# A graph network with attention on one core: weighed sums with the values stationary, scores in two rounds, mask and maximum in one operation

### What is the reference?

```python
def _L1_gnn_ref(h, W, adj):                       # h: [64, 128, 128]
    qkv = (h @ W).reshape(Bn, Nn, 3, H, HEAD_DIM).transpose(2, 0, 3, 1, 4)   # H = 4, HEAD_DIM = 32
    q, k, v = qkv[0], qkv[1], qkv[2]
    mask = jnp.where(adj == 0, -jnp.inf, 0.0)
    scores = jnp.einsum('bhid,bhjd->bhij', q, k) / np.sqrt(HEAD_DIM) + mask
    attn = jax.nn.softmax(scores, axis=-1)
    out = jnp.einsum('bhij,bhjd->bhid', attn, v)
    return out.transpose(0, 2, 1, 3).reshape(Bn, Nn, OUT_DIM)

x = _layernorm(x + _L0_gnn_ref(x, adj, ...), axis=-1)
x = _layernorm(x + _L1_gnn_ref(x, L1_gnn_W, adj), axis=-1)
```

### What does the change do?

The weighed sums take the values (64 columns of a head: 32 values, then ones) as the stationary operand and stream the turned exponentials. Two heads share a bank region, one in partitions 0 to 63 and one in 64 to 127. VectorE copies the 128x256 result to SBUF, and TensorE turns it back with two transposes, one slot later, before the division, which moves one slot on with all that follows it (`SLOTS` grows by one). The columns of ones are filled over the full 32 columns. The scores go into two banks, heads 0 and 1 first, heads 2 and 3 after the transposes of the exponentials. Mask addition and maximum of a head become one operation each, on negated scores, so that a minimum is taken, and the exponential has a scale of -1.

```diff
@@ -56,7 +56,7 @@
     SKIPS = Wih.shape[0]
     HEADS, HD = 4, D // 4
     EPS = 1e-5
-    MASKED = -3e38
+    MASKED = 3e38
     GB = 4
     GC = GB * T
     NG = B // GB
@@ -175,6 +175,7 @@
         prob = part(late, 2, 2)
         prob_t = part(late, 4, 2)
         y = part(late, 6, 3)
+        weighed_t = part(late, 10, 1)[:, 0].rearrange("p (n c) -> p n c", c=2 * T)
         attended = part(late, 9, 1)[:, 0].rearrange("p (n c) -> p n c", c=D)
         out_tile = part(late, 11, 3)
         stats = sb("stats", [128, 2, 2, GB, 6])
@@ -182,20 +183,20 @@
         var_eps = sb("var_eps", [128, 2, GB])
         rstd = sb("rstd", [128, 2, 2, GB])
         shift = sb("shift", [128, 2, 2, GB])
-        neg_max = sb("neg_max", [128, 2, HEADS])
+        least = sb("least", [128, 2, HEADS])
         rec = sb("rec", [128, 2, HEADS])
         HEAD = 12
-        SLOTS = HEAD + B + 7
+        SLOTS = HEAD + B + 8
         AX, H0, U, H1 = range(4)
         GATES_AT, OTHER_GATES_AT = 4, 0
-        TRANSPOSES, KQV, PROB_T, WEIGHED, SCORES = 0, 1, 2, 3, 4
+        TRANSPOSES, KQV, PROB_T, WEIGHED_T, WEIGHED, SCORES = 0, 1, 2, 3, 4, 6
         carrier = sem("carrier")
@@ -416,7 +419,10 @@
             return KQV if g else PROB_T
         def sums_at(t):
-            return KQV if t == B - 1 else WEIGHED
+            return WEIGHED + t % 2
+
+        def scores_at(h):
+            return bank[:, SCORES + h % 2, of(h // 2)]
         block = ctx.enter_context(nc.Block())
@@ -488,7 +494,7 @@
                 nc.gpsimd.tensor_tensor(lo, shaped(state[:, s.stream], s.p), hi.bitcast(F32),
                                         ALU.subtract).then_inc(state_lo_made, 1)
                 if s.p == SKIPS and pair.number == 0 and s.last and s.stream == 1:
-                    nc.gpsimd.memset(v_aug[:, :, :, :, HD:HD + 1], 1.0).then_inc(ones_made, 1)
+                    nc.gpsimd.memset(v_aug[:, :, :, :, HD:VW], 1.0).then_inc(ones_made, 1)
             pool.wait_ge(wqk_hi_made, 1)
             nc.gpsimd.tensor_tensor(wqk_lo[:], wqkv[:, 0:2 * D], wqk_hi[:].bitcast(F32), ALU.subtract).then_inc(wqk_lo_made, 1)
@@ -663,7 +669,7 @@
                     act.wait_ge(probt_made, seen(t - 1))
                     for h in range(HEADS):
                         last = nc.scalar.activation(by_head(prob[:, m])[:, h], by_head(masked[:, m])[:, h],
-                                                    ACT.Exp, bias=neg_max[:, m, h:h + 1])
+                                                    ACT.Exp, bias=least[:, m, h:h + 1], scale=-1.0)
                     last.then_inc(prob_made, 1)
                 for t in graph_at(n, 2):
                     act.wait_ge(probt_made, seen(t + 1))
@@ -694,7 +700,7 @@
                     nc.scalar.activation(k_t[:, g % 2], bank[:, KQV], ACT.Copy).then_inc(k_out, 1)
                 for g in group_at(n, 11 if n >= HEAD else 10):
                     act.wait_ge(q_made, seen(g + 1))
-                    nc.scalar.activation(q_t[:, g % 2], bank[:, queries_at(g)], ACT.Copy, scale=HD ** -0.5).then_inc(q_out, 1)
+                    nc.scalar.activation(q_t[:, g % 2], bank[:, queries_at(g)], ACT.Copy, scale=-HD ** -0.5).then_inc(q_out, 1)
             def lstm_step(s, pair):
                 if s.p < SKIPS or pair.number == 0 or s.first and s.stream == 0:
@@ -849,13 +855,13 @@
             def attention_slot(n):
                 resid_graphs = [(g, b) for g in group_at(n, 4) for b in (0, 1)] + [(g, b) for g in group_at(n, 5) for b in (2, 3)]
-                for t in graph_at(n, 4):
-                    dve.wait_ge(weighed_made, seen(t + 1))
+                for t in graph_at(n, 5):
+                    dve.wait_ge(turned_made, seen(t + 1))
                     weighed = bank[:, sums_at(t), 0:HEADS * VW].rearrange("p (h w) -> p h w", h=HEADS)
@@ -863,6 +869,11 @@
                         dve.wait_ge(resid_made, seen(g + 1))
                     stats_of(0, g, b, resid[:, g % 2])
                 for t in graph_at(n, 4):
+                    dve.wait_ge(weighed_made, seen(t + 1))
+
+                    dve.wait_ge(turned_made, seen(t - 1))
+                    nc.vector.tensor_copy(weighed_t[:, t % 2], bank[:, WEIGHED_T, 0:2 * T]).then_inc(weighed_out, 1)
+                for t in graph_at(n, 5):
                     dve.wait_ge(rec_made, seen(t + 1))
@@ -878,20 +889,18 @@
                     dve.wait_ge(scores_made, seen(t + 1))
                     dve.wait_ge(prob_made, seen(t - 1))
-                    nc.vector.tensor_tensor(by_head(masked[:, t % 2]), bank[:, SCORES:SCORES + HEADS, 0:T],
-                                            rows_of(mask[:], HEADS), ALU.add).then_inc(masked_made, 1)
-                for t in graph_at(n, 5):
+                    for h in range(HEADS):
+                        last = nc.vector.tensor_tensor_reduce(by_head(masked[:, t % 2])[:, h], scores_at(h), mask[:],
+                                                              1.0, 3.4e38, ALU.add, ALU.min, least[:, t % 2, h:h + 1])
+                    last.then_inc(max_made, 1)
+                for t in graph_at(n, 6):
                     moments_of(1, t // GB, t % GB)
                 for g, b in resid_graphs:
                     moments_of(0, g, b)
...
-                    dve.wait_ge(masked_made, seen(t + 1))
-                    nc.vector.tensor_reduce(neg_max[:, t % 2], by_head(masked[:, t % 2]), AX_X, ALU.max,
-                                            negate=True).then_inc(max_made, 1)
@@ -1068,6 +1077,14 @@
                         pe.wait_ge(setup_out, 3)
                     lstm_step(first_lstm_step(g))
+            def scores(t, heads):
+
+                g, slot = t // GB, t % GB
+                for h in heads:
+                    last = nc.tensor.matmul(scores_at(h), q_t[of(h, HD), g % 2, of(slot)], k_t[of(h, HD), g % 2, of(slot)],
+                                            start=True, stop=True)
+                return last
+
             def attention_slot(n):
                 for t in graph_at(n, 0):
                     g, slot = t // GB, t % GB
@@ -1077,11 +1094,8 @@
                         pe.wait_ge(gate_active[GATE_O], seen(ALL_STEPS))
-                    pe.wait_ge(masked_made, seen(t))
-                    for h in range(HEADS):
-                        last = nc.tensor.matmul(bank[:, SCORES + h, 0:T], q_t[of(h, HD), g % 2, of(slot)],
-                                                k_t[of(h, HD), g % 2, of(slot)], start=True, stop=True)
-                    last.then_inc(scores_made, 1)
+                    pe.wait_ge(max_made, seen(t))
+                    scores(t, (0, 1)).then_inc(half_scores_made, 1)
                 for t in graph_at(n, 2):
                     pe.wait_ge(prob_made, seen(t + 1))
@@ -1091,6 +1105,9 @@
                     for h in range(HEADS):
                         last = nc.tensor.transpose(by_head(bank[:, PROB_T])[:, h], by_head(prob[:, t % 2])[:, h], ident[:])
                     last.then_inc(probt_made, 1)
+                for t in graph_at(n, 0):
+                    pe.wait_ge(half_scores_made, seen(t + 1))
+                    scores(t, (2, 3)).then_inc(scores_made, 1)
                 for g in group_at(n, 8):
                     pe.wait_ge(x1_made, seen(g + 1))
@@ -1132,14 +1149,18 @@
                     if t % GB == 0:
                         pe.wait_ge(v_out, seen(t // GB + 1))
-                    if t == B - 1:
-                        pe.wait_ge(q_out, seen(NG))
-                    else:
-                        pe.wait_ge(attended_made, seen(t))
+                    pe.wait_ge(weighed_out, seen(t))
                     for h in range(HEADS):
-                        last = nc.tensor.matmul(bank[:, sums_at(t), of(h, VW)], by_head(prob_t[:, t % 2])[:, h],
-                                                v_aug[:, t // GB % 3, t % GB, h], start=True, stop=True)
+                        last = nc.tensor.matmul(bank[of(h % 2, VW), WEIGHED_T, of(h // 2)], v_aug[:, t // GB % 3, t % GB, h],
+                                                by_head(prob_t[:, t % 2])[:, h], start=True, stop=True)
                     last.then_inc(weighed_made, 1)
+                for t in graph_at(n, 4):
+                    pe.wait_ge(weighed_out, seen(t + 1))
+
+                    pe.wait_ge(attended_made, seen(t - 1))
+                    for half in (0, 1):
+                        last = nc.tensor.transpose(bank[:, sums_at(t), of(half)], weighed_t[:, t % 2, of(half)], ident[:])
+                    last.then_inc(turned_made, 1)
             lstm_phase(pe, lstm_step_or_two, attention_slot, PE_SLOTS_AFTER)
             for n in range(HEAD, SLOTS):
```

More of the change, by code:

```diff
@@ L260, in gnn_lstm_attention @@
         scores_made = counter("scores_made")
-        masked_made = counter("masked_made")
+        half_scores_made = counter("half_scores_made")
         max_made = counter("max_made")
@@ L266, in gnn_lstm_attention @@
         weighed_made = counter("weighed_made")
+        weighed_out = counter("weighed_out")
```

(17 more changed lines are left out.)

### Where does the old version spend its time?

One profiled execution on the slowest core, in us unless ns is written; L12 is line 12 of the kernel. 1 busy time (PEld: TensorE's weight loads), 2 busy tenths in 40 slices (PEclk: granted clock), 3 DMA queues, 4 the chain that ended last, 5 costly groups with the idle time before them and its releaser, 6 DMA issues. The chain is left out here.

```text
span 508.4 us, 10204 instructions
## 1 busy us (share of the span) xinstructions
PE 486.0 (96%) x3284; PEld 416.9 (82%) x3284; DVE 393.7 (77%) x914; ACT 370.6 (73%) x787; POOL 289.8 (57%) x386
## 2 busy tenths in 40 slices
PE   8999999889999899999999999789999999999994
PEld 7788888768877798998878777569988999889893
DVE  2478878876778877777776788588888998889884
ACT  2578777776657666666745645399999999999995
POOL 1356566662434323323322255757999999999865
PEclk9999999999999999999999999899999999999998
DMA  6511110000000000000000000001111122111012
GB/s 172 161 49 57 43 43 0 1 23 1 0 0 1 1 1 3 0 2 0 1 0 2 0 23 21 0 22 44 43 43 43 44 63 64 43 43 44 27 38 64
DMA packets 29973, 15.62 MB, mean 31 GB/s; under 512 B 960, under 2 KB 29920, under 8 KB 29920
## 3 DMA queue, kind: packets, MB, share of 16 engines
q1 hardware_dynamic: 28896, 14.36, 9.8%
q10 hardware_dynamic: 1024, 0.61, 0.4%
HBM read 10.76 MB, written 4.19 MB: 29 GB/s over the span
## 5 line engine op out<-in xcount | busy, mean ns | idle before, releaser
L602 ACT ACTIVATE late<-bank,gate_bias 128x512 f32<-128x512 f32 (+1 forms) x252 | 143.4, 637 | 28.3 <-PE bank L1005 25.4
L488 POOL TENSOR_TENSOR seq_lo<-late,seq_hi 128x512 fp32r<-128x512 f32 (+1 forms) x36 | 46.6, 1295 | 95.7 <-DVE seq_hi L783 94.7
L940 PE MATMUL bank<-seq_hi,wih_hi 128*128 128x512 f32 (+1 forms) x252 | 95.8, 380 | 1.7 <-ACT late L602 1.3
L945 PE MATMUL bank<-seq_lo,wih_hi 128*128 128x512 f32 (+1 forms) x252 | 93.6, 371 | 2.4 <-POOL seq_lo L507 2.4
L608 ACT ACTIVATE late<-late 128x512 f32<-128x512 f32 (+1 forms) x72 | 41.9, 582 | 70.8 <-DVE late L769 46.1
L941 PE MATMUL bank<-seq_hi,wih_lo 128*128 128x512 f32 (+1 forms) x252 | 93.1, 369 | 0.0
L488 POOL TENSOR_TENSOR state_lo<-late,state_hi 128x512 fp32r<-128x512 f32 (+1 forms) x36 | 43.9, 1219 | 72.2 <-DVE state_hi L783 72.2
L665 ACT ACTIVATE late<-late,neg_max 128x128 f32<-128x128 f32 x256 | 81.5, 394 | 2.1 <-DVE neg_max L889 0.9
L778 DVE SCALAR_TENSOR_TENSOR late<-late 128x512 f32<-128x512 f32 (+1 forms) x72 | 53.9, 749 | 31.6 <-ACT late L608 21.0
L765 DVE SCALAR_TENSOR_TENSOR late<-late 128x512 f32<-128x512 f32 (+1 forms) x72 | 69.6, 966 | 8.7 <-ACT late L602 8.6
L1140 PEld LDWEIGHTS bank<-early,late 128*128 128x128 f32 x512 | 63.3, 192 | 1.7 <-issue 0.2
(11 more groups left out here) (97 smaller groups left out, 995.3 us busy)
## 6 DMA issues: line engine op xcount, KB each, us to landing
early<-in_x SPq DMA_DIRECT2D x31, 256.0 KB, 2.8
out_x<-late SPq DMA_DIRECT2D x15, 256.0 KB, 2.2
early<-in_L_gnn_Wih SPq DMA_DIRECT2D x1, 768.0 KB, 5.6
early<-in_L_gnn_Whh SPq DMA_DIRECT2D x1, 768.0 KB, 7.3
early<-in_x ACTq DMA_DIRECT2D x1, 256.0 KB, 3.3
early<-in_L_gnn_Wih SPq DMA_DIRECT2D x1, 256.0 KB, 3.0
wqkv<-in_L_gnn_W ACTq DMA_DIRECT2D x1, 192.0 KB, 5.8
out_x<-late SPq DMA_DIRECT2D x1, 192.0 KB, 2.0
```

What stands on the lines that cost most here:

```text
L488: nc.gpsimd.tensor_tensor(lo, shaped(state[:, s.stream], s.p), hi.bitcast(F32), ALU.subtract).then_inc(state_lo_made, 1)
L602: nc.scalar.activation(gates[:, s.stream, gate, 0:COLS[s.p]], bank[:, gates_at(s, pair) + gate, 0:COLS[s.p]], ACT.Tanh, bias=gate_bias[:, ...
L940: nc.tensor.matmul(dst, hi, x_hi, start=start, stop=False)
L945: return nc.tensor.matmul(dst, hi, x_lo, start=False, stop=stop)
```

### How long did it take before?

| | us |
|---|---|
| median of 3 runs | 510.22 |
| lowest and highest | 509.52 to 511.48 |
| the profiled execution's own time | 510.16 |
| its span in the trace | 508.4 |
| busy, TensorE (PE) | 486.0 |
| busy, weight load (PEld) | 416.9 |
| busy, VectorE (DVE) | 393.7 |
| busy, ScalarE (ACT) | 370.6 |
| busy, GpSimd (POOL) | 289.8 |

### Did it help?

New time over old: 1.0956, so slower.

The changed kernel takes 560.17 us (median of 6, 556.87 to 567.21) against 509.96 us of the kernel before (6 runs): the ratio is 1.0956, with a 95% interval of 1.0911 to 1.1001. The ratios here leave disturbed executions out, so that some medians lie above what the ratio gives. The profiled execution took 562.15 us, its span is 560.4 us.

A forecast was written before the change was run, and what follows sets the result against it. TensorE was taken to bound the stage at 2.63 us a slot; falling to about 2.52 us, GpSimd's floor, saves 6 us over some 57 slots. 510.2 - 6 + 1 = 505 us, 8 times in 10 between 499 and 517 us.

The forecast's parts named there:

- TensorE bounds the slots, GpSimd is 0.15 us behind: One attention slot per graph, about 345 to 490 us: TensorE takes 2.63 us a slot, GpSimd 2.48 us.
- The scores in two rounds keep about 0.43 us, since the transposes between them hide the wait: Scores on TensorE's quarter-height tiles: split in two rounds, they still take about 0.43 us a slot.
- The new sums take 0.43 us if the column halves overlap: Weighed sums on TensorE: 0.84 us falls to about 0.43 us, assuming the 64-column halves overlap as the scores' tiles do.
- The two transposes that turn the sums back take at most 0.30 us: Turns on TensorE after the new sums: half of the four transposes' 0.59 us, at most 0.30 us.
- VectorE takes about 2.4 us a slot and stays under GpSimd: VectorE: fused pieces and the copy replace mask and maximum, about +0.1 us, giving 2.4 us a slot, under GpSimd.
- The longer drain costs about 1 us: End of the kernel: one step more, copy and turn before the reciprocal, adds about 1 us.
- The way to the other side: TensorE sums stay at 0.86 us, turns come on top: +0.25 us a slot, 524 us; slower by over 0.5% had 0.26.

### Why was the prediction wrong?

It forecast 505 us, with 499 to 517 us as the range; the kernel took 560.17 us. The main cause is that cutting the scores into two rounds, one before and one behind the transposes of the exponentials, made two short bursts in a form of the array that its neighbours do not share (tiles of 32 rows, where the neighbours use the whole array or tiles of 64 columns), each as long as the one burst before. In a kernel that differed only in that cut (four banks, no wait between the rounds) the time rose from 523.08 to 557.42 us: 34 us of the 49 us that the ratio of 1.0956 makes.

- **TensorE bounds the slots, GpSimd is 0.15 us behind**: right. TensorE stayed busy 50.00 of 50 us, before and after, and its chain has no wait for another engine. GpSimd never became the floor, as TensorE got slower, not faster.
- **The scores in two rounds keep about 0.43 us, since the transposes between them hide the wait**: this is the step that failed. The wait is not what costs: without it, and with four banks, a group of four slots took the same 13.45 us. Each round of two heads held TensorE for 0.42 us, as long as the four heads together (0.43 us), and the first whole-array product behind the second round took 0.43 us and not 0.24 us. That is 0.60 us a slot, on a forecast of none. The overlap of the four tiles had been read rightly, but it argues the other way: four heads run at once, so two heads fill only half of what the burst could carry and do not make it shorter (in the trace the instructions of two heads start over 0.22 us, those of four over 0.23 us). What of the 0.60 us is this and what the two changes of form is not separated by a run; with one change less in another place of the slot 0.15 us were saved.
- **The new sums take 0.43 us if the column halves overlap**: mis-sized. They do overlap: eight instructions of 128 streamed columns on tiles of 64 columns took 0.59 us, against 0.89 us for eight on the whole array. The forecast counted only their pace and left out the change into and out of the form; the saving was 0.25 us and not 0.41 us.
- **The two transposes that turn the sums back take at most 0.30 us**: mis-sized, 0.37 us, as they stood alone between the half-width sums and the quarter-height scores. With the turns placed behind whole-array work, in a kernel with one round of scores, a slot with a key product shrank from 2.67 to 2.52 us, and the time from 523.08 to 517.32 us. Sums and turns together came to 0.12 us more a slot, where 0.11 to 0.16 us less was forecast; with the scores in one round, and all else as changed but that the sums and their turned form share a bank, the kernel took 523.08 us, 1.0232 of the time before. So the change would have lost time without the rounds, too.
- **VectorE takes about 2.4 us a slot and stays under GpSimd**: the amount is right, 35.80 us over 15 slots, 2.39 us. The mask and maximum fused, and nothing else changed, left the kernel at 509.98 us, ratio 0.9996.
- **The longer drain costs about 1 us**: too little. From the start of the last graph's scores to the end of the span took 12.95 us before (495.45 to 508.4 us) and 16.0 us after (544.36 to 560.4 us), 3 us more. A slot there took 2.53 us and not 1.86 us. Its own pieces make 2.39 us of that (two rounds at 0.42, transposes 0.59, sums 0.59, turns 0.37); the other 0.14 us is a wait of TensorE for the fused mask and maximum, which now has to end before the next scores start.
- **The way to the other side** that was named, column halves that do not overlap (524 us), did not happen: the sums took 0.59 us. That the kernel with one round, at 523.08 us, came near that figure is chance.

The two effects add up. A group of four slots takes 10.59 us before, 12.98 us with the rounds alone, 11.13 us with the new sums alone (both with mask and maximum fused), and 13.45 us with both: 2.39 + 0.54 is 2.93 us, and 2.86 us was measured.

A smaller part of the profiled execution is the clock, which has two levels, 1.2 and 2.4 GHz. From 340 to 360 us TensorE was granted 0.79 of full speed on the mean, after it had been busy only 16.01 of the 20 us ahead; in the kernel before it had been busy 15.28 of those 20 us, and was granted 1.00 from 340 to 360 us. From 338.10 to 348.79 us a half of the scores took 0.73 us and four transposes 1.04 us; later in the stage, at full clock, these take 0.42 and 0.59 us, and all the pieces of that stretch together 6.2 us and not 10.7 us, so that 4.5 us went there. The kernel with two rounds in four banks had 1.00 from 340 to 360 us in its profiled execution, which took 556.85 us, so this is not the cause.

### What carries over to other kernels?

On TensorE count the changes of form in a period (quarter-height, half-width, whole), not only the instructions: a burst between two others of another form costs its passage, here 0.42 us and up to 0.2 us for what follows, whether it holds two heads on two tiles or four heads on four. Keep work of one form together, do not split it to fill a gap, and put a new whole-array step beside the other whole-array steps. When a change saves banks by splitting, price the split first, by the row of the short burst and not by the pace of the long one.

### What was not expected of the hardware?

- Four small instructions on two quarter-height tiles took 0.42 us and eight on four took 0.43 us, and whether two heads shared a bank did not matter (13.45 us a group of four slots either way).
- The fused add-and-minimum is two instructions on VectorE: 128 columns took 0.29 us and a read of the accumulator 0.08 us, but the next piece started 0.21 us after the one before. Four of them replaced 681 + 670 ns and left VectorE 13% less busy (38.14 us for 43.86 us in 19 slots).
